# Four of sixteen weight residuals computed on GpSimd instead of VectorE

## What was changed

`POOL_LOWS` is pieces 2, 5, 8 and 11, the second piece of each batch of two in the first eight batches. Their low halves are computed by GpSimd, in two instructions: the raw piece is multiplied by its scale in place, then the high half is subtracted. GpSimd waits for the rounding of the piece and for the count of the piece before it. VectorE leaves these four out, and ahead of the piece that follows each (3, 6, 9 and 12) waits for GpSimd's count.

```diff
+    POOL_LOWS = [ns[1] for ns in BATCHES[:NG] if len(ns) == 2]
...
         # GpSimd, behind its constants
+            def low_half(n):
+                e = n // 2
+                pool.wait_ge(whi, n + 1)
+                pool.wait_ge(wlo, n)
+                if n % 2 == 0:
+                    hi, lo, src = (*(w1s[:, e, part].rearrange("p m n -> p (m n)") for part in range(2)), raw(n))
+                else:
+                    hi, lo = (w2s[:, e, :, part] for part in range(2))
+                    src = raw(n).rearrange("p (h c) -> p h c", h=HC)
+                g.tensor_scalar(raw(n), raw(n), wsc[:, n:n + 1], None, ALU.mult).then_inc(scaled_raw, 1)
+                pool.wait_ge(scaled_raw, POOL_LOWS.index(n) + 1)
+                g.tensor_tensor(lo, src, hi, ALU.subtract).then_inc(wlo, 1)
+
+            for n in POOL_LOWS:
+                low_half(n)
...
         # VectorE
             def low_half(n):
                 e = n // 2
+                if n in POOL_LOWS:
+                    return
                 dve.wait_ge(whi, n + 1)
+                if n - 1 in POOL_LOWS:
+                    dve.wait_ge(wlo, n)
```

More of the change, by code:

```diff
@@ L278, in attention_moe @@
          l1_psum, hx_done, hi_done, lo_done, l2_psum, yu_done, yv_done, y_done, added) = (s[n] for n in names)
-        params_in = sem("params_in")
+        params_in, scaled_raw = sem("params_in"), sem("scaled_raw")
         x_in = [sem("x_in0"), sem("x_in1")]
```

## What the kernel has to compute

```python
x = x + attn(layernorm(x))      # Q, K = elu(x W + b) + 1; KV = K^T V; out = Q KV / (Q sum(K))
z = layernorm(x)
probs = softmax(z @ gate_w.T)   # 8 experts, the best two, renormalised -> combine
h = relu(einsum('td,ehd->teh', z, w1) + b1)          # w1: 8 x 1024 x 256
expert_out = einsum('teh,edh->ted', h, w2) + b2      # w2: 8 x 256 x 1024
x = x + einsum('ted,te->td', expert_out, combine)
```

## The kernel as it stood

| | before |
|---|---|
| median of 3 runs | 604.03 us (603.2 to 605.41) |
| profiled execution, its own time | 605.33 us |
| its span | 603.6 us |
| TensorE busy | 545.9 us (90%) |
| VectorE busy | 465.8 us (77%) |
| ScalarE busy | 285.0 us (47%) |
| GpSimd busy | 183.4 us (30%) |

### Its profile

One profiled execution on the slowest core, in us unless ns is written; L12 is line 12 of the kernel. 1 busy time (PEld: TensorE's weight loads), 2 busy tenths in 40 slices (PEclk: granted clock), 3 DMA queues, 4 the chain that ended last, 5 costly groups with the idle time before them and its releaser, 6 DMA issues.

```text
span 603.6 us, 14323 instructions
## 1 busy us (share of the span) xinstructions
PE 545.9 (90%) x3900; PEld 417.5 (69%) x3901; DVE 465.8 (77%) x1277; ACT 285.0 (47%) x521; POOL 183.4 (30%) x162
## 2 busy tenths in 40 slices
PE   6999999587774779999999999999999999998992
PEld 5777777477673647676677777777777777775771
DVE  6899996889999687867767786867777786866671
ACT  3999899355364233333433343433343343433340
POOL 4000000007777672232242322323242322324222
PEclk9999999876766779999999999999999999999898
DMA  8957722767874875535644353534444353424110
GB/s 300 406 213 294 277 92 82 245 196 241 293 245 173 248 212 107 113 70 87 75 70 74 70 87 72 84 72 76 83 70 76 70 83 53 73 47 72 26 29 0
DMA packets 69514, 79.31 MB, mean 131 GB/s; under 512 B 43872, under 2 KB 55904, under 8 KB 67296
## 3 DMA queue, kind: packets, MB, share of 16 engines
q1 hardware_dynamic: 56176, 61.47, 34.1%
q0 software_dynamic: 13296, 17.32, 16.8%
HBM read 41.26 MB, written 29.11 MB: 117 GB/s over the span
## 4 chain that ended last, share of the span: by engine, by line
PE 71%; DVE 15%; DMA 5%; issue 4%; SPq 2%; ACT 1%; DVEq 0%; ACTq 0%; POOL 0%; POOLq 0%
PE ps L1596 28%; PE ps L1617 17%; PE ps L1619 8%; PE ps L1438 5%; PE ps L1446 5%; PE ps L1456 5%; DMA zin<-zsplit 3%; DVE bn_st L828 2%; PE ps L1418 2%; DVE x L1157 2%; DVE ps L1143 1%; DVE newton L783 1%; SPq L445 1%; DMA rows_by_expert<-pad_rows 1%; DVE wts L783 1%
## 5 line engine op out<-in xcount | busy, mean ns | idle before, releaser
L1596 PE MATMUL ps<-zin,w_split 128*128 128x256 f16 (+1 forms) x1872 | 202.6, 268 | 12.5 <-DMA zin<-zsplit 12.1
L1596 PEld LDWEIGHTS ps<-zin,w_split 128*128 x1872 | 174.3, 100 | 37.1 <-issue 15.0
L564 POOL DMA_INDIRECT out<-wkv_sb,meta x71 | 110.6, 1558 | 264.0 <-ACT wkv_sb L750 251.0
L1617 PE MATMUL ps<-w_split,hhi 128*128 x568 | 170.9, 379 | 2.1 <-DVE yv L1280 1.3
L729 ACT ACTIVATE hhi<-hx 128x512 f16<-128x512 f32 (+1 forms) x156 | 91.5, 592 | 130.7 <-DVE hx L1292 130.2
L1292 DVE SCALAR_TENSOR_TENSOR hx<-ps,l_scale,b_scaled 128x512 f32<-128x512 f32 (+1 forms) x156 | 106.2, 699 | 19.1 <-PE ps L1596 10.8
L1619 PE MATMUL ps<-w_split,hlo 128*128 x568 | 113.0, 273 | 0.0
L545 POOL DMA_INDIRECT rows_by_expert<-rows,idx x64 | 66.0, 1031 | 146.8 <-ACT rows L670 124.5
L1299 DVE SCALAR_TENSOR_TENSOR hlo<-hx,hhi 128x512 f16<-128x512 f32 (+1 forms) x156 | 99.6, 638 | 6.4 <-ACT hhi L729 0.2
L1619 PEld LDWEIGHTS ps<-w_split,hlo 128*128 128x128 f16 x568 | 55.6, 98 | 61.0
L750 ACT ACTIVATE wkv_sb<-yv,meta 128x256 f32<-128x256 f32 x71 | 36.1, 508 | 108.4 <-DVE yv L1280 104.8
(11 more groups left out here) (189 smaller groups left out, 554.5 us busy)
## 6 DMA issues: line engine op xcount, KB each, us to landing
w_split<-w SPq DMA_DIRECT2D x14, 1024.0 KB, 8.8
rin<-rows_by_expert SPq DMA_DIRECT2D x32, 272.0 KB, 2.7
x_ring<-x SPq DMA_DIRECT2D x16, 512.0 KB, 4.7
q_transposed<-qt_ring SPq DMA_DIRECT2D x8, 512.0 KB, 3.0
qt_ring<-q_transposed SPq DMA_DIRECT2D x8, 512.0 KB, 5.5
out<-x SPq DMA_DIRECT2D x8, 512.0 KB, 6.6
rows_by_expert<-pad_rows SPq DMA_DIRECT2D x9, 272.0 KB, 10.8
w_stage<-w SPq DMA_DIRECT2D x2, 1024.0 KB, 7.4
```

The costliest lines, as they stand in the source:

```text
L564: g.indirect_dma_start(out=out, out_offset=bass.IndirectOffsetOnAxis(ap=meta[:, u, h, E:E + 1], axis=0), in_=y[:, u % 2, h], in_offset=Non ...
L1596: ins = t.matmul(ps[:, k, h * TS:h * TS + W], w, zin[:, u % 2, zz, 0:W], start=(n == 0), stop=(n == 3 * CC - 1))
L1617: t.matmul(ps[:, 4 + h], hhi[u % 2][:, c, h * P:(h + 1) * P], both, start=(c == 0), stop=False)
```

## Measured

Change in run time: +4.1%.

| | before | after |
|---|---|---|
| median | 603.62 us (602.61 to 605.41, 4 runs) | 628.84 us (626.3 to 629.41, 4 runs) |
| ratio, 95% interval | | 1.0408 (1.0384 to 1.0431) |
| profiled execution, its own time (span) | 605.33 us (603.6 us) | 626.3 us (624.5 us) |
| TensorE busy | 545.9 us | 555.9 us |
| VectorE busy | 465.8 us | 475.6 us |

VectorE has lost four instructions of 2.35 us and is busy 9.8 us longer. Both profiled executions lie at one end of their runs, the one before near the longest and the one after at the shortest, so their difference, 21.0 us, is smaller than that of the medians, 25.2 us.

A forecast was written before the change was run, and what follows sets the result against it. TensorE was taken to pace most of the first stage, VectorE its end and the second stage. 604.0 us plus 4.3 us for the later start of the second stage gave 608.3 us, range 604.0 to 611.5 us.

The forecast's parts named there:

- shortens nothing: First stage, TensorE setting the pace: taking four 2.35 us subtractions off VectorE gains nothing if GpSimd's count stays ahead of ScalarE's rounding.
- may cost a microsecond more: First stage: pieces 3, 6 and 9 also wait for GpSimd, which has about one 12 us slot per piece.
- The end of the stage: Piece 12 waits for GpSimd's count of piece 11; first second-stage denominator at about 120.2 instead of 115.9 us, 4.3 us kept.
- The scaling from small shapes: GpSimd's two passes over 2048 columns, from 256-column times: 12.4 us, or 9.6 us with fixed parts; estimate 11 us.
- The other side it named: End of first stage: multiply at most 3.3 us, subtraction 4.5 us, kernel about 605 us; chance within half a per cent 0.34.

## Looking back

### Why the prediction of a small loss was wrong

**The main cause.** GpSimd's passes held VectorE. In three slots of the first stage (a slot is the time of one group of 512 tokens, 11.8 us before) a step of four columns, 0.2 us long by itself, lasted 2.6 and another 3.9 us, each ending with the GpSimd pass beside it. Behind them in VectorE's queue stands the step that reads a product for the keys out of PSUM, and TensorE may not write its next product there until that is done; TensorE idled 4.2 us in each slot and then ran for some 3 us in the first and 5 us in the last of them at the 1.2 GHz level (granted clock 0.50). This made the three slots 19.1 us longer in total. With three pairs of passes of the same size run on idle memory, all low halves still on VectorE and no compute engine waiting for GpSimd, the kernel took 631.31 us instead of 604.22 us; with only pieces 2, 5 and 8 moved it took 624.77 us. With the held steps of these slots written as four instructions of one column each, the changed kernel took 616.47 us. The forecast was 608.3 us (604.0 to 611.5), the result 628.84 us.

The Trainium skill's page "SBUF — State Buffer", section "SBUF: two separate sides", describes the SBUF port pair that VectorE shares with GpSimd as "an **exclusive lock**, not a bandwidth split", held for a whole instruction. The trace of the changed kernel agrees for the four-column steps: they end where the passes end, to within 0.04 us.

**The step that failed:** that moving work off VectorE "shortens nothing" in this stage but also costs nothing there, as long as the count of finished pieces stays ahead. The first half held: TensorE sets the pace, and no slot became shorter. The count did stay ahead in the slots, and no engine waited for it there. But the prediction treated GpSimd as an engine beside VectorE, with waits by semaphores as the only link. Its sum, 604.0 + 4.3 = 608.3 us, had no term for the three slots; beside it stood only that waits ahead of pieces 3, 6 and 9 "may cost a microsecond more". The slots cost 19.1 us, by another mechanism than such waits.

**The end of the stage came nearly as told.** The prediction had GpSimd taking 11 us for piece 11, the last of the four, and the second stage starting 4.3 us later, with all of it kept to the end. GpSimd took 10.1 us (5.94 and 4.06 us), the first denominator came 3.6 us later, and with piece 11 alone moved the kernel took 607.29 us, 3.1 us more than before. The two passes stand where no matmul covers them: VectorE, which would have done the piece in 2.35 us, sat idle for 5.8 us.

**The scaling from small shapes held as a bound.** From passes of 256 columns, at 0.879 and 0.670 us, the prediction had 7.0 and 5.4 us, 9.6 us together if 0.2 us of each small pass were fixed, and 11 us as its estimate; in the slots the passes took 5.45 and 4.06 us, 9.5 us together. That fits the figure with a fixed part, but the small passes were of other kinds (the first added a constant, and both wrote float32), so it does not show that part.

**The other side it named,** a fast multiply and about 605 us, did not come: the multiply took 5.45 us, not 3.3 us. A faster multiply would have shortened the first hold; the second, of 3.9 us, came from the subtraction.

### What to carry to other kernels

Before moving elementwise work to GpSimd, list what VectorE runs in those microseconds: here passes of 5.45 and 4.06 us held instructions of 0.2 us, and everything queued behind them. Where GpSimd must work beside VectorE, the form of VectorE's instructions matters: with the three scalar steps written as 128x1 instead of 128x4, 12.4 of the 25.2 us came back. In these traces a tiny instruction whose length was in microseconds and whose end fell on another engine's end was a held one, though it showed as busy time and no wait named it.

### What the runs showed of the hardware

- A VectorE scalar step from SBUF to SBUF of 128x4 was held by both GpSimd passes; steps of 128x1 were not held (four in 0.33 us beside the multiply, and beside the subtraction a reciprocal of 128x1 in 0.16 us). The Trainium skill's page "Advanced Engine Details and Errata", section "VectorE Performance Modes", gives a condition on the shape under which such an instruction uses both ports: the major sizes of source and destination both even, or both odd, over 1 and equal. Both shapes agree with it.
- A VectorE step with two tensors from SBUF was not held by the multiply (0.15 us beside it) and was held by the subtraction (3.92, 4.07 and 4.08 us in the three slots, with the scalar steps in columns). The Trainium skill's page "SBUF — State Buffer", section "SBUF: two separate sides", has such steps blocked by a GpSimd instruction that reads SBUF. The trace agrees for the subtraction and differs for the multiply, which reads its piece from SBUF; the measurement decides. Why the multiply let them pass was not settled.
- The order can be the other way round: where a VectorE step of 0.70 us with two tensors from SBUF started with GpSimd's last multiply (126.05 and 126.03 us), the multiply lasted 5.94 us instead of 5.45 us, and with that piece alone moved it did so again (5.95 us). That VectorE held it is what the times suggest; it was not tested.
